# A Flamingo-style layer on one core: 40 uniform units of maxima, the last scores moved up, expert 3's rows turned behind expert 2's first layer, the residual turned into the picks' banks

## The diff under test

- **40 units.** Tiles 1 to 3 get units of three heads (462 columns) inside each group of four heads, and one more unit for the fourth head of the three tiles together: three matmuls of 154 columns with three different stationary operands into one bank, one reduce. Five units to a group, 40 in all. `shares` is 7, 6, 5, 5, 6, 5, 5, 1. `FIRST_HEADS` goes from 6 to 4, so POOL masks 12 heads instead of 10 ahead of its constants. The wait for POOL's part goes from round 0 to the sixth of the first units.
- **Last scores.** `scores(7)` leaves its place in round 7 and stands in round 6 behind `values(5)`, ahead of `count(0)` and `last_values(5)`.
- **Expert 3's rows.** `gather(3)` and `turn_results(1)` stand behind the whole of `up(2)`; `high_rows(3)` behind `hidden(2)`; `gather(4)` and `high_rows(4)` behind chunk 1 of expert 3's first layer. Other `turn_results` stand behind chunk 1 instead of 2. `hidden(2)` loses ScalarE's copy, VectorE makes it. VectorE's order: `low_weights(5)`, half of `split_hidden(2)` and `low_rows(3)` now come ahead of `results_and_weights` for experts 0 to 2; `results_out(3)` ahead of `low_rows(6)`.
- **Residual.** `add_residual` becomes eight transposes of `X` into the `turn` banks, ahead of `turn_results(7)`; the picks add on top, tile by tile for both banks; `turn_sums` becomes eight transposes, with no residual left in `sc`. `mark_tokens(7, 0)` goes ahead of `results_out(7)`.

```diff
-def groups_of_heads(qt):
-    if qt == 0:
-        return [(4 * n, 4, P) for n in range(4)]
-    return [(0, 3, C), (3, 3, C), (6, 3, C), (9, 3, C), (12, 2, C), (14, 2, C)]
+def units_of_maxima(b, i):
+    return [(b, (0,), 4 * i, 4, P), *((b, (qt,), 4 * i, 3, C) for qt in range(1, QT)),
+            (b, tuple(range(1, QT)), 4 * i + 3, 1, C)]
...
-        shares = (7, 8, 6, 6, 6, 5, 5, 1)
+        shares = (7, 6, 5, 5, 6, 5, 5, 1)
-        FIRST_HEADS = 6
+        FIRST_HEADS = 4
...
# ScalarE
+                    if then_rows is not None and c == 1:
+                        high_rows(then_rows)
-                    if e >= ON_CHIP and c == 1:
+                    if e > ON_CHIP and c == 1:
...
-                if e + 1 < E:
+                if PICKED < e < E - 1:
                     high_rows(e + 1)
-                hidden(e)
+                hidden(e, PICKED + 1 if e == PICKED else None)
+                if e == ON_CHIP:
+                    high_rows(PICKED)
# TensorE, maxima
+                    for n, qt in enumerate(tiles):
+                        o = ps[:, n * nh * keys:(n + 1) * nh * keys].rearrange("p (h k) -> p h k", h=nh)
+                        mm = pe.matmul(o, qT[:, 0, b, qt * P:qt * P + P], kTr[:, b, h0:h0 + nh, 0:keys],
+                                       start=(n == 0), stop=(qt >= 2), skip_group_check=True)
...
             turn_rows(1)
+            pe.wait_ge(kTr_ready, 1)
             maxima(maxima_first[5:6])
...
-                if g == 0:
-                    pe.wait_ge(kTr_ready, 1)
...
-                if g < NG:
+                if g < NG - 1:
                     scores(g)
...
+                if g == NG - 2:
+                    scores(NG - 1)
                 if g == FIRST_PLACED:
                     count(0)
...
-                    if finished is not None and c == (1 if e == E - 1 else FC - 2):
+                    if finished is not None and c == (FC - 2 if e == ON_CHIP else 1):
                         turn_results(finished)
...
-                if ON_CHIP < e < E - 1:
+                if PICKED < e < E - 1:
                     gather(e + 1)
-                up(e, 1 if e == ON_CHIP else e - 2 if e >= ON_CHIP + 2 else None, PICKED if e == ON_CHIP else None)
+                up(e, e - 2 if e > PICKED else None, PICKED + 1 if e == PICKED else None)
+                if e == ON_CHIP:
+                    gather(PICKED)
+                    turn_results(1)
...
-                    mm = pe.matmul(sc[:, h, n * P:n * P + P], sumT[:, h, n * P:n * P + P], identf[:, :], start=False,
-                                   stop=True, skip_group_check=True)
+                    mm = pe.transpose(sc[:, h, n * P:n * P + P], sumT[:, h, n * P:n * P + P], identf[:, :])
...
-                pe.wait_ge(h_ready, FC * (E - 1) + h + 1)
-                pe.matmul(sc[:, h, :], identf[:, :], X[:, QT * h:QT * h + QT, :].rearrange("p n d -> p (n d)"),
-                          start=True, stop=False, skip_group_check=True)
+                for n in range(QT):
+                    pe.matmul(turn[h][:, n * P:n * P + P], X[:, QT * h + n, :], identf[:, :], start=(n == 0),
+                              stop=False, is_transpose=True, skip_group_check=True)
...
-            add_residual(0)
+            for h in range(2):
+                add_residual(h)
             turn_results(E - 1)
-            pick_results(E - 2, 0)
-            pick_results(E - 2, 1)
-            add_residual(1)
-            for h in range(2):
-                pick_results(E - 1, h)
+            for n in range(tiles_of(E - 2)):
+                for h in range(2):
+                    pick_results(E - 2, h, n)
+            for n in range(ST):
+                for h in range(2):
+                    pick_results(E - 1, h, n)
# VectorE
             low_weights(SPLIT_FIRST)
+            low_weights(SPLIT_FIRST + 1)
+            split_hidden(2, (0,))
+            low_rows(3)
             results_and_weights(slice(0, 3))
             results_out(0)
+            split_hidden(2, (2,))
             results_out(1)
-            low_rows(3)
-            split_hidden(2)
-            low_weights(SPLIT_FIRST + 1)
...
             split_hidden(4)
+            results_out(3)
             low_rows(6)
-            results_out(3)
...
+            mark_tokens(7, 0)
             results_out(7)
             split_results(7)
-            mark_tokens(7, 0)
```

More of the change, by code:

```diff
@@ L782, in _, with hidden @@
             act.wait_ge(wo_in, 32)
-            def hidden(e):
+            def hidden(e, then_rows=None):
                 if e >= 2:
@@ L1277, in _, with pick_results @@
             for e in range(ON_CHIP, E):
-                if ON_CHIP < e < E - 1:
+                if PICKED < e < E - 1:
                     gather(e + 1)
-                up(e, 1 if e == ON_CHIP else e - 2 if e >= ON_CHIP + 2 else None, PICKED if e == ON_CHIP else None)
+                up(e, e - 2 if e > PICKED else None, PICKED + 1 if e == PICKED else None)
+                if e == ON_CHIP:
+                    gather(PICKED)
+                    turn_results(1)
                 if e > ON_CHIP:
                     down(e - 1)
-            def pick_results(e, h, pieces=None):
-                pieces = range(tiles_of(e)) if pieces is None else pieces
-                for n in pieces:
-                    pe.wait_ge(y_split, tiles_picked(e, n))
-                    pe.wait_ge(pick_ready, tiles_picked(e, n))
-                    for part in range(2):
-                        mm = pe.matmul(turn[h][:, :], y_part[e - STORED][:, part, n, :],
-                                       pick(e, n)[:, h * QT * P:(h + 1) * QT * P],
-                                       start=(e == STORED and n == part == 0),
-                                       stop=(e == E - 1 and n == ST - 1 and part == 1), skip_group_check=True)
-                if e == E - 1 and pieces[-1] == ST - 1:
+            def pick_results(e, h, n):
+                pe.wait_ge(y_split, tiles_picked(e, n))
+                pe.wait_ge(pick_ready, tiles_picked(e, n))
+                for part in range(2):
+                    mm = pe.matmul(turn[h][:, :], y_part[e - STORED][:, part, n, :],
+                                   pick(e, n)[:, h * QT * P:(h + 1) * QT * P], start=False,
+                                   stop=(e == E - 1 and n == ST - 1 and part == 1), skip_group_check=True)
+                if e == E - 1 and n == ST - 1:
                     mm.then_inc(sum_ps, 1)
```

36 lines of the change are left out of this document (16 added, 20 removed).

## The computation

```
x: (2, 512, 128), ctx: (2, 154, 128); 16 heads of 8; 8 experts, hidden 512, top 2, capacity 160
x = x + tanh(gx) * attention(layernorm(x), ctx)      # causal mask on (512, 154), softmax, Wo
n = layernorm(x).reshape(1024, 128)
probs = softmax(n @ Wr); topv, topi = top_k(probs, 2); topv /= sum(topv)
onehot = one_hot(topi, 8); rank = cumsum(onehot, axis=0)
keep = (rank <= 160) * onehot; w = einsum('tk,tke->te', topv, keep)
h = gelu(n @ W1[e] + b1[e]); y = h @ W2[e] + b2[e]   # for each expert e
x = x + tanh(gf) * einsum('te,etd->td', w, y)
```

## Baseline

| | us |
|---|---|
| runs | 135.87, 136.82, 136.83 |
| median | 136.82 |
| the profiled execution | 136.11 |
| its span in the profile | 133.9 |
| TensorE busy | 123.0 (92%) |
| VectorE busy | 100.9 (75%) |
| ScalarE busy | 74.2 (55%) |
| POOL busy | 80.1 (60%) |

### Profiler output for the unedited kernel

One profiled execution on the slowest core, in us unless ns is written; L12 is line 12 of the kernel. 1 busy time (PEld: TensorE's weight loads), 2 busy tenths in 40 slices (PEclk: granted clock), 3 DMA queues, 4 the chain that ended last, 5 costly groups with the idle time before them and its releaser, 6 DMA issues.

```text
span 133.9 us, 2253 instructions
## 1 busy us (share of the span) xinstructions
PE 123.0 (92%) x700; PEld 85.5 (64%) x705; DVE 100.9 (75%) x264; ACT 74.2 (55%) x135; POOL 80.1 (60%) x126
## 2 busy tenths in 40 slices
PE   5998988899989999999998989999789999999990
PEld 2443754464554656664427946999669999987680
DVE  5599947766577464649999998799299999697862
ACT  4923676173636081725753778882398797761030
POOL 6769869999998723103157878872047576883000
PEclk9999999999999999999999999999999999999999
DMA  3899891000450000000029911111760100101725
GB/s 94 253 230 212 235 262 59 5 0 10 149 157 0 0 5 0 0 0 0 2 50 301 369 55 59 42 40 40 123 185 29 36 23 30 52 33 37 234 84 157
DMA packets 18922, 12.23 MB, mean 91 GB/s; under 512 B 3324, under 2 KB 16895, under 8 KB 18912
## 3 DMA queue, kind: packets, MB, share of 16 engines
q1 hardware_dynamic: 16800, 9.33, 27.4%
q0 software_dynamic: 992, 1.86, 4.0%
q10 hardware_dynamic: 1120, 0.92, 2.0%
HBM read 7.25 MB, written 5.06 MB: 92 GB/s over the span
## 4 chain that ended last, share of the span: by engine, by line
PE 53%; DVE 15%; POOL 12%; issue 9%; DMA 6%; SPq 1%; ACT 1%; POOLq 0%; DVEq 0%
PE sc L1235 6%; PE av L966 6%; PE turn L910 6%; DVE top L1369 5%; POOL slots L578 5%; PE av L1251 4%; PE av L974 4%; PE turn L1290 4%; PE sc L1251 3%; PE turn L923 3%; DMA X<-x 3%; PE turn L929 2%; PE sc L942 2%; POOL shared L505 2%; DMA slots<-rows,slot_of 2%
## 5 line engine op out<-in xcount | busy, mean ns | idle before, releaser
L1369 DVE TENSOR_REDUCE top<-turn 128x3 fp32r<-128x462 f32 (+2 forms) x44 | 26.2, 606 | 13.6 <-PE turn L910 7.4
L621 POOL DMA_INDIRECT results<-p,result_of x15 | 17.3, 1152 | 13.5 <-DVE p L1658 8.6
L715 ACT ACTIVATE p_all<-sc 128x1024 f32<-128x1024 f32 x16 | 15.5, 1022 | 16.6 <-PE sc L942 16.6
L910 PE MATMUL turn<-shared,q_all 128*128 128x462 f32 (+2 forms) x44 | 20.3, 468 | 2.5 <-DVE top L1369 0.8
L578 POOL DMA_INDIRECT slots<-rows,slot_of x16 | 17.6, 1100 | 8.2 <-issue 7.6
L1235 PE MATMUL sc<-q_all,w_all 128*128 128x320 f32 x96 | 17.9, 322 | 0.1
L789 ACT ACTIVATE late<-sc,B 128x320 f32<-128x320 f32 x32 | 14.9, 522 | 1.9 <-PE sc L1235 1.8
L910 PEld LDWEIGHTS turn<-shared,q_all 128*128 128x128 f32 x44 | 8.3, 189 | 10.8 <-ACT q_pack_all L678 3.8
L1235 PEld LDWEIGHTS sc<-q_all,w_all 128*128 128x128 f32 x96 | 14.2, 188 | 1.1 <-DVE q_all L1648 0.7
L1675 DVE TENSOR_TENSOR shared<-late,shared 128x640 fp32r<-128x640 f32 x16 | 13.1, 822 | 0.3
L569 POOL TENSOR_SCALAR_AFFINE_SELECT p_all<-p_all 128x512 f32<-128x512 f32 x7 | 4.5, 637 | 8.2 <-ACT p_all L715 8.2
(11 more groups left out here) (256 smaller groups left out, 280.8 us busy)
## 6 DMA issues: line engine op xcount, KB each, us to landing
W<-w SPq DMA_DIRECT2D x8, 256.0 KB, 3.1
p_all<-w SPq DMA_DIRECT2D x8, 256.0 KB, 4.6
slots<-slot SPq DMA_DIRECT2D x1, 1386.0 KB, 10.4
results<-zeros SPq DMA_DIRECT2D x2, 512.0 KB, 9.3
parts_all<-slots SPq DMA_DIRECT2D x5, 198.0 KB, 2.9
X<-x SPq DMA_DIRECT2D x2, 256.0 KB, 3.6
xn_all<-results SPq DMA_DIRECT2D x2, 256.0 KB, 4.0
xn_all<-results ACTq DMA_DIRECT2D x2, 256.0 KB, 4.2
```

Source lines behind the costliest of these rows:

```text
L621: nc.gpsimd.indirect_dma_start(out=results, out_offset=bass.IndirectOffsetOnAxis(ap=result_of[0:m, e, n:n + 1], axis=0), in_=y[0:m, e % 2, ...
L715: act.activation(p0[:, t, heads, :], sc[:, heads, :], ACT.Exp, scale=SCALE).then_inc(sc_free, 1)
L910: mm = pe.matmul(o, qT[:, 0, b, qt * P:qt * P + P], kTr[:, b, h0:h0 + nh, 0:keys], start=True, stop=(qt >= 2), skip_group_check=True)
L1369: dve.tensor_reduce(top[:, qt, h0:h0 + nh, 3 * HD], ps[:, 0:nh * keys].rearrange("p (h k) -> p h k", h=nh), AX.X, ALU.max).then_inc(turn_f ...
```

## A guess before measuring

TensorE was taken as busiest in every stage, VectorE as pacing round 0, and POOL's way back as the end's bound. Attention -0.6 and experts and end -1.7 gave -2.3: 133.8 from 136.11, stated as 134.0, range 132.6 to 135.7.

## Timing with the edit

Run time went down by 1.0%.

| | before | after |
|---|---|---|
| median of 6 runs each, same chip | 136.38 us (135.87 to 136.83) | 135.62 us (134.12 to 136.16) |
| ratio, 95% interval | | 0.9898 [0.9861, 0.9935] |
| profiled execution: time, span | 136.11, 133.9 | 136.11, 133.6 |
| the changed kernel twice more, 6 runs each, beside other kernels | 136.86; 136.86 | 135.16, 0.9839 [0.9786, 0.9893]; 135.35, 0.9878 [0.9829, 0.9928] |

A forecast was written before the change was run, and what follows sets the result against it.

The forecast's parts named there:

- heads, up to `scores(0)`: Ahead of the rounds: POOL masks 12 heads instead of 10, all of it on the path, +0.55 us.
- round 0: Attention's first round, paced by VectorE's reduces: six units instead of eight, -1.3, and -0.4 more around `pack(1)`.
- rounds 5 and 6: Late attention rounds: larger units cost VectorE +1.0 us, all put on TensorE's path, bounds 0.5 and 1.2.
- expert 3, at `down(2)`: Around expert 3's rows: TensorE's waits are filled and `up(3)`'s third matmul starts earlier, -1.25 us at `down(2)`.
- last transfer of results, with attention's part: Way back: POOL's first transfer 0.75 later, then back to back, the last 1.2 earlier, plus attention's 0.6.
- first final piece: At the end: waits for the sum of the choices, whose transfer comes 1.2 earlier; starts 1.7 earlier, without attention's part.
- The short unit: Attention's unit of three matmuls of 154 columns: 0.33 us and 0.1 for the mask, 0.43; upper bound 0.88.
- The transfers back stay 1.58 apart: Rival, way back: last transfer at 121.8, first final piece at 130.0, total -0.4, 135.7 to 136.4 us; chance 0.12.
- The short matmuls do not overlap: Rival, attention: 0.88 a unit instead of 0.43, eight units +3.6, total +1.3, 137.5 us; chance 0.05.
- Attention gives nothing: Rival: rounds 5 and 6 and the last scores eat round 0's gain, total -1.3, 134.8 to 135.5 us; chance 0.18.
- The way back is not the bound: Rival, end: POOL's transfers run closer and TensorE's 2.5 us is gained, total -3.1, 133.0 us; chance 0.10.
- The clock: Rival, end: with sixteen more transposes TensorE's clock falls to 1.2 GHz, total about +2, 138.5 us; chance 0.02.

The follow-up runs named there:

- after_again: The unchanged whole change, timed again and profiled a second time, against the kernel before: 135.35 us, ratio 0.9878; profiled execution 135.41, an early start.
- short_as_one: The whole change with each unit of three short matmuls made one matmul of 462 columns, against the kernel before: 134.26 us, ratio 0.9853.
- after: First profile of the whole change, an execution of 136.11 us that began late; that kernel's median 135.62, ratio 0.9898 to the kernel before.
- expert3_only: The kernel before with only the new order around expert 3 on TensorE, ScalarE and VectorE, against the kernel before: 135.91 us, ratio 0.9922.
- rows_early: The whole change with choice rows loaded from `x` long before the end, so nothing waits for the way back, against the kernel before: 133.46 us, 0.9808.
- scores_back: The whole change with `scores(7)` put back in round 7, against the kernel before: 135.04 us, ratio 0.9829.
- halves: The whole change with the first two final pieces ahead of the second sum of the choices, against the kernel before: 134.95 us, ratio 0.9876.
- tail_only: The kernel before with only the residual in the picks' banks, single picks, transposes and the mark moved up, against the kernel before: 136.94 us, 0.999.
- whole_again: The whole change run once more for its spread and a second profile, against the kernel before: 135.16 us, ratio 0.9839.

## Review

### Why the prediction was near, and where it was off

The forecast was 134.0 with a range of 132.6 to 135.7; 135.62 lies 0.08 inside its upper edge, and the later medians (135.16, 135.35) lie inside too. The direction and the bound (the way back) were right, the gain was too large: 2.3 against 1.3 by the pooled medians and 1.4 to 2.2 by the ratios. A part of the miss is the choice of 134.0, from one execution of 136.11, over the 134.5 that the same sum gave on the median. By its own steps, before against `after_again`, from the timelines (scores at 20.26, 27.00, 32.09, 38.90, 46.78, 53.17, 61.01 before; 20.27, 25.66, 31.11, 36.92, 44.93, 51.51, 59.95 after):

| step | forecast | measured |
|---|---|---|
| heads, up to `scores(0)` | +0.55 | +0.01 |
| round 0 | -1.7 | -1.35 |
| round 1 | 0 | +0.36 |
| round 2 | -0.75 | -1.00 |
| rounds 3 and 4 | -0.1 | +0.32 |
| rounds 5 and 6 | +1.0 | +0.60 |
| last scores | +0.4 | +0.26 |
| **attention** | **-0.6** | **-0.80** |
| expert 3, at `down(2)` | -1.25 | -0.92 |
| last transfer of results, with attention's part | -1.8 | -1.70 |
| TensorE's sums of bank 0 | -3.1 | -2.8 (129.85 to 127.08) |
| second sum of the choices | -1.8 | **-0.50** |
| first final piece | -2.3 | -1.03 |

- *Heads.* Priced as if they lay in line. POOL began the longer multiplication 0.29 sooner than before (12.34, 12.63) and ended it 0.23 later; what the rounds wait for moved by as much, and the unit ahead of `scores(0)` is short by the rest. The full microsecond of VectorE that I put on the path in rounds 5 and 6 came to 0.60, all in round 5: `pack(7)`'s maxima still wait, 0.33 for 0.23.
- *The short unit* was right: 0.42 as 0.32 for a matmul of 462 columns and the 0.10 that short_as_one showed, for 0.43. Its follower came 0.56 behind it at 51.91, a little over the 0.5 that I gave as a mark.
- *Expert 3.* The marks came: no wait ahead of `gather(3)`, and in `after_again`, with attention's 0.6 taken off the forecast, `low_rows(3)` done at 96.6 (96.9 forecast) and POOL's first transfer at 98.75 (99.1). `up(3)` waits 0.29 for ScalarE's rows and 0.2 for VectorE's; with it the gain is 0.92 in this profile, and -1.06 for the part alone in time.
- *The way back.* The last transfer came where I put it (121.07 - 1.2 - 0.6 = 119.3; 119.37), but not by the reason. I had POOL as the bound from its first transfer on. It caught up: its 15 transfers took 1049 ns at the mean against 1152, and it waited 1.64 in `after` (1.63 in `after_again`) for expert 5's results ahead of the last three. The pace is set by `down(5)`'s end.
- *The failed step* is the one that took the loads along: "that comes 1.2 earlier, so the piece starts 0.57 + 1.2 = 1.7 earlier". With attention's 0.6 it is 1.8 for the second sum, and 0.50 was measured. The sum held the loads' length at that of before; they took 5.3 us at the median, not 4.1. No step of mine looked at what else moves on the DMA engines in these 5 us; the earlier trace rows show the wait for the loads and not what makes their length. short_as_one, with the fetch behind the loads, put the second sum at 126.30, 2.3 ahead of before (its last transfer 2.25 ahead), as steps like mine would have it, and that execution took 133.70.
- *Late starts.* TensorE's first unit is at 12.0 to 13.2 in the 14 profiles, in both kinds of kernel, by how long the first projection and the fills behind it take (0.70 and 2.75 in `after_again`, 1.27 and 2.96 in expert3_only). What differs is TensorE's clock. Its matmuls begin at 1.50 in every profile, and it reaches full speed at different times. Fills of 512 columns start 0.42 apart in `after` (7.00, 7.42), half as fast, as at the lower of the clock's two levels, and 0.22 apart only from 7.8 on; in `after_again` they are 0.22 apart from 6.5 on. The trace's record of the full clock begins at 4.5 to 6.6 in the ten profiles whose first unit is at 12.0 to 12.6, and at 7.0 to 7.7 in the four with 12.8 to 13.2. Before, eight units in round 0 and POOL's constants covered a late start; with six units it is passed on. A start 0.8 later (expert3_only, 12.98 for 12.19) moved `values(7)` by 0.24 with the units of before; a start 0.87 later (13.11 for 12.24) moved it by 0.96 with the new ones. So attention's 0.8 shrinks to 0.1 in an execution that begins late (69.00 for expert3_only, 68.92 for `after`). I had a single profile of before, an early one, and took its idle 0.64 as a constant.
- *Rivals.* "The transfers back stay 1.58 apart" is out: they closed up. "The short matmuls do not overlap" is out. "Attention gives nothing" holds for late starts only. "The way back is not the bound" is out: rows_early shows it is, by 1.7 us. *The clock* as the rival had it, lowered at the end by the transposes, is out too: in the profile of `after` it is 1.00 up to 128.45, where TensorE's work ends, and 0.70 in the 5.15 us behind, where it has none; that makes the 0.96 of the last stage. Sixteen transposes did not lower it, where the Trainium skill (TensorE: Matmul & The Clock Gate, Part 4: PE-mode transpose) says of a transpose that it "doesn't count as PE-busy the same way".

**What stays open.** That a fetch among the loads makes them longer rests on 13 profiles and on the one late part of sixteen in them; the fetch moved as a side effect of other edits, and no kernel moved it alone. What makes all parts of the loads 0.4 later in `after_again` is not shown, and neither is why the full clock comes earlier in one execution than in another. Which engine's instructions the fetch brings the trace does not say. From the changed kernel to scores_back it moved from 123.2 to 127.2 by an edit that only moves four matmuls, while halves, whose edits are on VectorE, has it at 124.05; so its place can't be read off the source. How often executions start late is not known beyond the 14, nor is the share of late starts in the 1.3 us between the forecast and the median of the 18 told from the loads': in the profiles an early start with long loads ran at 135.13 and 135.41, a late one at 136.11.

### What to carry to other kernels

When work at the end is shortened on one engine, look first at which path ends last there: `tail_only` took 1.4 us of TensorE's work away there and gave nothing. The time of a transfer from its issue to its landing is not a constant: read the DMA view of the stretch into which it will move. Here another packet of 1.0 to 1.2 us on one of 16 engines went, in three profiles, with one part of each load that landed 0.75 to 1.0 us behind the other fifteen, and the sum waits for all parts. And take the idle time ahead of a stage from more than one profile: a reserve of half a microsecond that the change uses up may have been covering a start that varies by a whole one.

### What the runs showed of the hardware

- An instruction fetch of 0.02 MB kept one DMA engine for 1.0 to 1.2 us (6.0 to 7.8% of 16 engines in 1 us), and loads of 4 x 256 KB around it landed up to 1.2 us later, with one of their 16 parts 0.75 to 1.0 us behind the others (`halves`, `after_again`, `whole_again`); 0.5 us behind their issue it went with a second issue of 1.6 to 1.7 us instead of 0.4.
- TensorE's full clock was granted from 4.5 to 7.7 us of the span on, in 14 profiles whose first matmul starts at 1.5; the four latest (7.0 to 7.7) are the four late starts, 12.8 to 13.2 for 12.0 to 12.6.
- POOL's first indirect transfer behind a wait starts 0.83 us after the data are ready (116.65 to 117.48; 116.16 to 117.00) and takes 1.27 or 1.60 us, where the two behind it take 0.97.
- Three matmuls of 154 columns, a load each and one mask, cost TensorE 0.10 us more than one matmul of 462 columns and its mask (0.71 us for seven, `after_again` against short_as_one).
- 20 matmuls of 512 columns in fp32r with a load each took 0.24 to 0.26 us each (8 in 2.09, 12 in 2.89, `after`) at the clock of 1.00, between two stretches of eight transposes (1.04 and 1.15).
